# Small-table rows of the first block by one-hot products, and repeated products in the head

## The edit

The host puts the fields with small tables first, reorders ids and weights to match, and sends the 20 small tables as one array of ten cuts of 128 rows. For the first block TensorE repeats each small field's row-in-cut over 128 partitions, VectorE compares it with the partition's number (a one-hot matrix), TensorE multiplies that with all ten cuts of the table, and VectorE masks the right cut and sums over the cuts. GpSimd gathers only the other 19 fields. Later blocks gather all 39 as before. ScalarE takes over the rounding copies of the weights. TensorE also repeats a product of no use: 48 times before the timeline, 7 and 5 times at events -2 and 0.

```diff
+CUTS = 10
+HOT_AT = (0, 1, 2, 3, 5)
+HOTS = FIRST_FIELDS // len(HOT_AT)
+FOUND_AT = (6, 7, 0, 1, 2, 3, 5)
+FOUNDS = -(-FIRST_FIELDS // len(FOUND_AT))
+AWAKE = 48
+AWAKE_AT = {-2: 7, 0: 5}
...
             sp.dma_start(ids_now[:], ids[0]).then_inc(ids_loaded, 16)
+            sp.dma_start(places[:], places_in).then_inc(places_loaded, 16)
+            sp.dma_start(counts[:], counts_in).then_inc(places_loaded, 16)
+            sp.dma_start(eye[:], eye_in).then_inc(places_loaded, 16)
+            sp.dma_start(small, small_in).then_inc(small_loaded, 16)
             sp.dma_start(stage_w0a, w0a_in).then_inc(w0_loaded, 16)
...
             pool.wait_ge(ids_loaded, 16)
-            for f in range(FIELDS):
+            for f in range(FIRST_FIELDS, FIELDS):
                 gather(f)
...
+            def place_hot(n):
+                dve.wait_ge(placed, n + 1)
+                dve.tensor_scalar(hot[:, n * HOTS * P:(n + 1) * HOTS * P], psum[:, HOT_AT[n], :], counts[:, 0:1],
+                                  None, ALU.is_equal).then_inc(hot_ready, 1)
+            def keep(g):
+                lo, hi = g * FOUNDS, min(FIRST_FIELDS, (g + 1) * FOUNDS)
+                n = hi - lo
+                dve.wait_ge(found, g + 1)
+                dve.tensor_tensor(masked[:, g % 2, 0:n * CUTS * DIM].rearrange("p (f d) -> p f d", d=DIM),
+                                  psum[:, FOUND_AT[g], 0:n * CUTS * DIM].rearrange("p (f d) -> p f d", d=DIM),
+                                  cut_hot[:, lo:hi, :].rearrange("p f c -> p (f c)").unsqueeze(2)
+                                  .to_broadcast([P, n * CUTS, DIM]), ALU.mult).then_inc(masked_ready, 1)
+                dve.wait_ge(masked_ready, g + 1)
+                dve.tensor_reduce(rows_kept[:, :, lo:hi].rearrange("p d f -> p f d"),
+                                  masked[:, g % 2, 0:n * CUTS * DIM].rearrange("p (f c d) -> p f d c", f=n, d=DIM),
+                                  AX.X, ALU.add).then_inc(kept, 1)
...
+            for n in range(len(HOT_AT)):
+                place_hot(n)
...
             dve.wait_ge(w0_loaded, 48)
             dve.tensor_tensor(stage_w0a, stage_w0a, stage_w0b, ALU.add).then_inc(setup_v, 1)
             dve.wait_ge(setup_v, 2)
             dve.tensor_scalar(stage_w0a, stage_w0a, 0.5, None, ALU.mult).then_inc(setup_v, 1)
...
+            for g in range(len(FOUND_AT)):
+                keep(g)
...
+            act.copy(sel[:].rearrange("p s m -> p (s m)"), stage_sel).then_inc(sel_ready, 1)
+            act.copy(w1x[:, 0, :], w1[:, HALF, :]).then_inc(w_high, 1)
+            for n, c in enumerate(split_chunks):
+                act.copy(w1h[:, n], w1[:, c:c + PAIR, :]).then_inc(w_high, 1)
+            act.wait_ge(folded, 1)
+            act.copy(stage_own, acc[0][0:FIELDS, 0:MAPS]).then_inc(own_ready, 1)
+            act.copy(w0h[:].rearrange("p c m -> p (c m)"), stage_w0a).then_inc(w_high, 1)
...
+            def stay_awake(times):
+                for _ in range(times):
+                    pe.matmul(hid[:, 1, 0:P], eye[:], eye[:], start=True, stop=True)
...
+                if e in AWAKE_AT:
+                    stay_awake(AWAKE_AT[e])
                 if kind_of(e + FILL_LEAD) in tuple("T" + LAYER0 + TOWER):
                     fill(e + FILL_LEAD, i)
...
+            for f in range(FIRST_FIELDS):
+                ins = pe.matmul(psum[:, HOT_AT[f // HOTS], f % HOTS * P:(f % HOTS + 1) * P],
+                                eye_b[:, f:f + 1].to_broadcast([FIRST_FIELDS, P]), place_b[:], start=True, stop=True)
...
+            for f in range(FIRST_FIELDS):
+                pe.wait_ge(hot_ready, f // HOTS + 1)
+                ins = pe.matmul(psum[:, FOUND_AT[f // FOUNDS], f % FOUNDS * width:(f % FOUNDS + 1) * width],
+                                hot[:, f * P:(f + 1) * P], small[:, f * width:(f + 1) * width], start=True, stop=True)
...
             pe.wait_ge(setup_v, 3)
             for c in range(CH0):
                 ins = pe.matmul(acc[0][0:FIELDS, 0:MAPS], fold[:, c, :], stage_w0a[:, c * MAPS:(c + 1) * MAPS],
                                 start=(c == 0), stop=(c == CH0 - 1))
             ins.then_inc(folded, 1)
+            pe.wait_ge(kept, FOUND_AT.index(7) + 1)
+            stay_awake(AWAKE)
             pe.wait_ge(sel_ready, 1)
```

More of the change, by code:

```diff
@@ L199, in own_squares, with build @@
     return fold
-def build(nc, ids, tables, sel_in, fold_in, w0a_in, w0b_in, w1_in, dense_in, top1_in, b1_in, top2_in, b2_in,
+def build(nc, ids, tables, places_in, small_in, counts_in, sel_in, fold_in, w0a_in, w0b_in, w1_in, dense_in, top1_in, b1_in, top2_in, b2_in,
           top3_in, eye_in, out):
@@ L298, in build @@
         y_row = sb("y_row", [1, P + BATCH])
+        counts = sb("counts", [P, 1 + CUTS])
+        places = sb("places", [FIRST_FIELDS, P], I32)
+        place_i = sb("place_i", [FIRST_FIELDS, P], I32)
+        place_b = sb("place_b", [FIRST_FIELDS, P], BF16)
+        eye_b = sb("eye_b", [FIRST_FIELDS, FIRST_FIELDS], BF16)
+        cut_i = sb("cut_i", [P, FIRST_FIELDS], I32)
+        cut = sb("cut", [P, FIRST_FIELDS])
+        cut_hot = sb("cut_hot", [P, FIRST_FIELDS, CUTS])
         x_dram = nc.dram_tensor("x_dram", (RING, 2, CH1, COLS), F32, kind="Internal").ap()
@@ L303, in build @@
         stage_w0b = products[:, 0, 0:CH0 * MAPS]
+        small = products[:, 2:6, :].rearrange("p n c -> p (n c)")[:, 0:FIRST_FIELDS * CUTS * DIM]
+        hot = products[:, 6:9, :].rearrange("p n c -> p (n c)")[:, 0:FIRST_FIELDS * P]
+        masked = products[:, 9, :].rearrange("p (a c) -> p a c", a=2)[:, :, 0:FOUNDS * CUTS * DIM]
         stage_own = stage_w0a[0:FIELDS, OWN * MAPS:(OWN + 1) * MAPS]
@@ L312, in build @@
         all_loaded = sem("all_loaded")
+        places_loaded = sem("places_loaded")
+        small_loaded = sem("small_loaded")
+        place_ready = sem("place_ready")
+        cut_ready = sem("cut_ready")
+        placed = sem("placed")
+        hot_ready = sem("hot_ready")
+        found = sem("found")
+        masked_ready = sem("masked_ready")
+        kept = sem("kept")
+        own_ready = sem("own_ready")
+        w_high = sem("w_high")
         w0_loaded = sem("w0_loaded")
@@ L459, in _ @@
             sp.dma_start(stage_sel, sel_in).then_inc(sel_loaded, 16)
-            sp.dma_start(eye[:], eye_in).then_inc(sel_loaded, 16)
             sp.dma_start(w1[:].rearrange("p c m -> p (c m)"), w1_in).then_inc(w1_loaded, 16)
@@ L542, in lay_out @@
                 lo, hi = FIELD_PARTS[part]
-                dve.wait_ge(gathered[part], 16 * (hi - lo) * (b + 1) + i * (16 * (hi - lo)))
+                here = b == 0 and part == 0
+                if here:
+                    dve.wait_ge(kept, len(FOUND_AT))
+                else:
+                    dve.wait_ge(gathered[part], 16 * (hi - lo) * (b + part) + i * (16 * (hi - lo)))
                 if b > 0:
@@ L550, in lay_out @@
                                     flat[:, bass.ds(at, hi - lo)])
+                if here:
+                    dve.tensor_copy(rows_kept[:, :, FIELDS:FPAD],
+                                    rows_kept[:, :, HALF:HALF + 1]).then_inc(laid_out[part], 1)
+                    return
                 if lo <= HALF < hi:
@@ new lines, in _ @@
+            dve.memset(feat_d[0:NEXT, :], 0.0).then_inc(setup_v, 1)
+            dve.wait_ge(places_loaded, 48)
+            dve.tensor_copy(eye_b[:], eye[0:FIRST_FIELDS, 0:FIRST_FIELDS])
+            dve.tensor_scalar(place_i[:], places[:], P - 1, None, ALU.bitwise_and).then_inc(place_ready, 1)
+            dve.wait_ge(place_ready, 1)
+            dve.tensor_copy(place_b[:], place_i[:]).then_inc(place_ready, 1)
+            dve.wait_ge(ids_loaded, 16)
+            dve.tensor_scalar(cut_i[:], ids_now[:, 0:FIRST_FIELDS], 7, None,
+                              ALU.logical_shift_right).then_inc(cut_ready, 1)
@@ L646, in _ @@
+            dve.wait_ge(cut_ready, 1)
+            dve.tensor_copy(cut[:], cut_i[:]).then_inc(cut_ready, 1)
+            dve.wait_ge(cut_ready, 2)
+            dve.tensor_tensor(cut_hot[:], cut[:].unsqueeze(2).to_broadcast([P, FIRST_FIELDS, CUTS]),
+                              counts[:, 1:].unsqueeze(1).to_broadcast([P, FIRST_FIELDS, CUTS]),
+                              ALU.is_equal).then_inc(cut_ready, 1)
+            for n in range(len(HOT_AT)):
+                place_hot(n)
             dve.memset(act2[:], 0.0).then_inc(top2_act, 1)
@@ L648, in _ @@
             dve.memset(w1x[NEXT:P, 1, :].bitcast(F32), 0.0)
[L649 to L652, removed]
             dve.wait_ge(w0_loaded, 48)
@@ L657, in _ @@
             dve.tensor_scalar(stage_w0a, stage_w0a, 0.5, None, ALU.mult).then_inc(setup_v, 1)
[L659 to L664, removed]
+            dve.wait_ge(cut_ready, 3)
+            for g in range(len(FOUND_AT)):
+                keep(g)
+            w0h_flat = w0h[:].rearrange("p c m -> p (c m)")
+            w0l_flat = w0l[:].rearrange("p c m -> p (c m)")
+            rest_l = slice(REST_AT[1], REST_AT[1] + REST)
```

(47 more changed lines are left out.)

## What the kernel has to compute

```python
e = stack([tbl_f[ids[:, f]] for f in range(39)], axis=1)      # 1024 x 39 x 16, f32
z0 = einsum('bid,bjd->bdij', e, e)                            # all pairs of fields
cur0 = relu(z0 @ W0)                                          # 1521 -> 128 maps
next_h, direct0 = split(cur0, 2)                              # 64 and 64
z1 = einsum('bid,bjd->bdij', e, next_h)
cur1 = relu(z1 @ W1)                                          # 2496 -> 128 maps
z = concatenate([direct0, cur1]).sum(over the 16 dims)
h = relu(concatenate([z, dense_ctx]) @ W_top1 + b_top1)
h = relu(h @ W_top2 + b_top2)
y = h @ W_top3
```

## The kernel as it stood

| | us |
|---|---|
| median of 3 runs | 814.29 |
| lowest, highest | 812.99, 820.65 |
| the profiled execution, its own time | 814.05 |
| its span in the trace | 812.0 |
| TensorE matmul busy | 747.9 (92%) |
| VectorE busy | 669.0 (82%) |
| ScalarE busy | 479.9 (59%) |
| GpSimd busy | 570.3 (70%) |

### One profiled run, no edit

One profiled execution on the slowest core, in us unless ns is written; L12 is line 12 of the kernel. 1 busy time (PEld: TensorE's weight loads), 2 busy tenths in 40 slices (PEclk: granted clock), 3 DMA queues, 4 the chain that ended last, 5 costly groups with the idle time before them and its releaser, 6 DMA issues.

```text
span 812.0 us, 10199 instructions
## 1 busy us (share of the span) xinstructions
PE 747.9 (92%) x2790; PEld 488.9 (60%) x2790; DVE 669.0 (82%) x622; ACT 479.9 (59%) x661; POOL 570.3 (70%) x436
## 2 busy tenths in 40 slices
PE   1018999999999999999999999999999999999997
PEld 1005556666666667666666667666666667666664
DVE  4006789997989889997989889997989889998984
ACT  0016456776667666766666667766666666666651
POOL 6767717888878887888878887888878874334341
PEclk8557999999999999999999999999999999999999
DMA  6008989899898999899899979999798989999690
GB/s 204 7 15 230 237 210 261 239 244 237 215 265 221 232 213 268 229 248 243 197 251 249 245 184 255 245 237 254 212 268 207 238 213 257 232 246 258 189 266 16
DMA packets 70927, 177.43 MB, mean 219 GB/s; under 512 B 22542, under 2 KB 27918, under 8 KB 70775
## 3 DMA queue, kind: packets, MB, share of 16 engines
q1 hardware_dynamic: 60919, 174.57, 83.1%
q0 software_dynamic: 9984, 2.58, 3.3%
HBM read 174.43 MB, written 2.63 MB: 218 GB/s over the span
## 4 chain that ended last, share of the span: by engine, by line
PE 90%; POOL 5%; issue 2%; DVE 1%; ACT 1%; DMA 0%; ACTq 0%
PE psum L855 38%; PE psum L897 14%; PE psum L865 11%; PE psum L904 7%; PE psum L837 6%; PE psum L872 6%; POOL rows L478 5%; PE psum L811 2%; PE psum L830 2%; PE psum L819 2%; PE psum L881 1%; PE psum L888 1%; PE psum L889 1%; PE psum L783 1%; DVE products L568 0%
## 5 line engine op out<-in xcount | busy, mean ns | idle before, releaser
L568 DVE TENSOR_TENSOR products<-products,psum 128x1024 f32<-128x1024 f32 x320 | 380.2, 1215 | 19.8 <-ACT psum L720 15.3
L478 POOL DMA_INDIRECT rows<-tbl_dram,ids_now x312 | 317.3, 1017 | 86.3 <-issue 72.5
L855 PE MATMUL psum<-products,w 128*128 128x512 f32 x728 | 343.7, 594 | 2.4 <-DVE products L568 2.4
L487 POOL TENSOR_TENSOR zl<-products,zh 128x1024 fp32r<-128x1024 f32 x90 | 214.2, 2380 | 120.9 <-ACT zh L707 120.5
L855 PEld LDWEIGHTS psum<-products,w 128*128 128x128 f32 x728 | 137.6, 189 | 111.4 <-issue 94.0
L701 ACT ACTIVATE zh<-psum 128x1024 fp32r<-128x1024 f32 (+1 forms) x128 | 117.3, 917 | 107.1 <-PE psum L837 107.1
L707 ACT CAST zh<-products 128x1024 fp32r<-128x1024 f32 x122 | 124.6, 1045 | 69.6 <-DVE products L568 69.6
L576 DVE TENSOR_TENSOR zl<-psum,zh 128x1024 fp32r<-128x1024 f32 x96 | 117.1, 1220 | 16.8 <-ACT psum L702 16.7
L702 ACT ACTIVATE psum<-psum 128x1024 f32<-128x1024 f32 (+1 forms) x128 | 116.2, 908 | 0.8
L897 PE MATMUL psum<-zh,w1h 128*128 128x512 f32 x244 | 108.2, 443 | 0.0
L837 PE MATMUL psum<-xsel,sel 104*128 104x512 f32 (+1 forms) x224 | 99.8, 517 | 3.8 <-DVE xsel L558 1.9
(11 more groups left out here) (62 smaller groups left out, 615.6 us busy)
## 6 DMA issues: line engine op xcount, KB each, us to landing
products<-x_dram SPq DMA_DIRECT2D x320, 256.0 KB, 5.5
products<-x_dram SPq DMA_DIRECT2D x640, 128.0 KB, 5.7
rows<-tbl_dram,ids_now POOLq DMA_INDIRECT x312
x_dram<-xrows SPq DMA_DIRECT2D x32, 80.0 KB
w<-w_dram SPq DMA_DIRECT2D x1, 1280.0 KB, 9.3
top<-top_dram SPq DMA_DIRECT2D x2, 512.0 KB, 10.5
products<-w0a_dram SPq DMA_DIRECT2D x1, 448.0 KB, 3.5
products<-w0b_dram SPq DMA_DIRECT2D x1, 448.0 KB, 4.0
```

Of the source, the lines that this page charges most:

```text
L478: pool.indirect_dma_start(rows[:, f * DIM:(f + 1) * DIM], None, tables[f], bass.IndirectOffsetOnAxis(ap=ids_now[:, f:f + 1], axis=0)).then ...
L487: pool.tensor_tensor(zl[:, lo(e), :], products[:, prod(e), :], zh[:, half(e), :].bitcast(F32), ALU.subtract).then_inc(low_p, 1)
L568: dve.tensor_tensor(to, to, hid[:, tile % 2:tile % 2 + 1, :].to_broadcast([P, PAIR, COLS]), ALU.mult).then_inc(multiplied, 1)
L855: ins = pe.matmul(acc[tile % 2], w1[:, c + n, :], products[:, prod(e), n * COLS:(n + 1) * COLS], start=(opens(e) and n == 0), stop=(closes ...
```

## Measured

The edit saved 3.4% of the run time.

The changed kernel takes 788.35 us (median of 4 runs, 787.32 to 789.08) against 814.67 (4 runs): a ratio of 0.9664 (below 1 is faster), 95% interval 0.9625 to 0.9703, 26.3 us less. Its profiled execution took 787.32 us with a span of 785.5, against 812.0.

A forecast was written before the change was run, and what follows sets the result against it. GpSimd's 39 gather issues were taken to bound the kernel until 54.93 us, with TensorE over 90% busy after. 814.3 - 24.8 (gathers) + 1 (tie) - 3 (clock) + 1 (inserted repeats) = 788.5; likeliest 788 us, range 782 to 795.

The forecast's parts named there:

- Twenty gathers of 1.24 us are worth 24.8 us: In the head, before the first transpose: removing 20 GpSimd gathers, 0.94 and 0.30 us of issue each, saves 24.8 us.
- The new work fits into the time of the remaining gathers, and three paths meet near 30 us: Before the first transpose: gathers and lay-out near 29 us, VectorE's weight splits near 28, TensorE's repeats 27 to 31.
- VectorE's nineteen operations: VectorE's lookups in the head: five comparisons and fourteen operations on 480 or 512 columns, about 0.62 us each, 12 us.
- 0.23 us per repeat: TensorE before the first transpose: 48 repeats at 0.23 us each, as in the fold, or 11 us.
- The 1 us taken off for the tie: At the first transpose: all three paths meet near 30 us, so 1 us is taken off the saving.
- The clock is worth 3 us, 2 after the inserted repeats: First twelve microseconds after the transpose: TensorE kept awake runs at full clock, 3 us, 1 less for twelve inserted repeats.
- The sum, 788.5: Whole kernel: 814.3 - 24.8 + 1 - 3 + 1 = 788.5 us.
- Slower only if the new work runs one after another: Head: VectorE's lookups, weights behind small tables and repeats run in series past 55 us, about 825 us; chance slower 0.02.

## Review

### Why the prediction was right

The main cause: GpSimd issued 39 gathers one after another, 1.24 us each, and for most of these 48 us every other engine waited for them (VectorE was done with the weights at 17.4 us, TensorE stood idle for 42.8 us). Twenty fewer moved the first transpose from 54.93 to 29.38 us, 25.55 of the 26.5 us by which the span fell. With the 20 gathers put back and everything else of the change kept, the kernel took 812.5 us again (ratio to the kernel before 0.9994, 0.9947 to 1.0041); with the gathers left out of the old kernel and nothing else done, the span fell from 812.0 to 788.0 and the time from 815.0 to 792.3 us. So the missing gathers are necessary for the saving and nearly enough for it.

- *Twenty gathers of 1.24 us are worth 24.8 us.* Right. It came out 0.8 us better, since fewer issues were slowed: beside VectorE's work on the weights single issues took up to 2.34 us, and the stretched ones add up to 1.70 us over 0.94 each before and 0.84 after. The change moves part of that work to ScalarE, but that the move did it was not tried, and it is at least in part luck: in variants of the changed kernel that differ only in TensorE's repeats the stretched issues add up to anything from 0.71 to 2.40 us. The Trainium skill, "SBUF — State Buffer", section on the two separate sides, says that GpSimd cannot write DMA descriptors while some VectorE copies in SBUF hold a port pair that both share. An issue of 1.33 us at 13.09 in the old kernel, beside such copies of the weights, agrees with it. Others were slowed beside subtractions with both inputs in SBUF (1.77 us at 18.09, when the gathers alone were left out), and issues stayed at 0.94 to 0.95 us beside VectorE's masks (one input in PSUM) and sums (one input, in SBUF) at 15 to 25 us in the changed kernel.

- *The new work fits into the time of the remaining gathers, and three paths meet near 30 us.* Right in its ends: lookups done on VectorE at 25.04 us (25 forecast), weights at 28.17 (28), repeats at 29.50 (27 to 31). Two prices behind them were off and cost nothing. VectorE's nineteen operations took 14.3 us, not 12 (a sum over the cuts 0.98 where 0.62 was counted). And 0.23 us per repeat was right by luck: it was read from the fold, whose 14 instructions make seven products, so it is the price of one instruction at the lower clock, while a repeat is two instructions of 0.114 us at the full one. The 1 us taken off for the tie was wrong: the transpose followed the end of the gathers' lay-out by 0.14 us with the repeats and without them, so lay-out sets it, and the repeats fill a wait.

- *The clock is worth 3 us, 2 after the inserted repeats.* This is the term that was mis-sized. From the transpose to the first layer-1 product the changed kernel took 16.85 us where the old one took 17.78: 0.93. Without any repeats it took 18.16, yet the span was the same 785.5 us. The first product came 1.64 us later then, but the next three steps took 4.14 us instead of 5.79, since the granted clock stayed at 1.00 there; with the repeats it was 0.67 on average at 48 to 52 us. The forecast priced the clock where the head was slow and did not ask where it would fall next. The repeats did not bring that fall in: the old kernel, which has none, took 5.79 us for these steps too. What brings it in some of these kernels and not in others stays open: TensorE waited 2.36 us before the first product both with the repeats and without them.

- *The sum, 788.5.* That it lies within 0.2 us of the measured 788.35 is luck: the transpose moved 1.75 us more than the 23.8 counted (24.8 less the 1 for the tie), the clock gave 1.07 less than the 2 counted, and the two errors largely cancel.

- *Slower only if the new work runs one after another.* It did not: the 1.6 MB of small tables landed by 9.49 us, TensorE's lookups started while VectorE still waited for weights, and VectorE could begin on the weights at 12.69 us (about 14 forecast).

### What to carry to other kernels

Count the instructions of a serial prologue and their pitch: 39 issues of 1.24 us were 48 us that no busy share showed as the limit. Replacing gathers from small tables by one-hot products paid here because TensorE and VectorE were idle in that time; with the other work ending at 28 to 29.5 us, beside the last gathers, still fewer gathers could have gained little without shortening that work too. Before adding products of no use to hold TensorE's clock, follow the clock past the gap they fill, in the old kernel and in the new: 1.64 us won by them at 46 us were gone by 57, because the kernel without them happened to keep the full clock where the old kernel and this one lost it.

### What the runs showed of the hardware

The granted clock in the records was not TensorE's speed before its first recorded change. In the kernel with only the gathers left out TensorE idled 16.66 us before the first transpose, and a window there reads 1.00:

```profile
28.00:32.00 4.00, 1.04 (x4) 0.49 (x4) 0.49 (x2) 0.17 (x1) 1.30 (x2) 1.00 0.06 4
```

Yet the four transposes took 1.04 us, as in the old kernel at a granted clock of 0.50, and 0.60 at full speed in the changed kernel. In the same way the fold's 14 instructions took 3.21 us in the old kernel and 1.72 in the changed one, where TensorE had worked for 7 us just before, both in windows that read 1.00. Windows of the changed kernel, inside one run of equal lookup products:

```profile
11.00:12.00 1.00, 1.00 (x5) 1.00 (x5) 0.00 (x0) 0.00 (x0) 0.69 (x2) 1.00 1.12 308
12.00:13.00 1.00, 1.00 (x5) 1.00 (x5) 0.31 (x1) 0.00 (x0) 0.76 (x1) 1.00 1.37 306
13.00:15.00 2.00, 2.00 (x16) 2.00 (x15) 1.97 (x3) 0.36 (x1) 1.63 (x2) 1.00 0.90 298
```

The rate rises from 5 to 8 instructions per us at an unchanged 1.00. The Trainium skill, "TensorE: Matmul & The Clock Gate", section "What's actually happening", says that the throttled state is the default and that activity lifts it, and under "Seeing it yourself" that the recorded clock events have been seen to be unreliable; these rows agree with both. Durations of equal instructions are the safer reading.
